# One exponential for each score bank, and score matmuls that wait bank by bank, in a conditioned transformer layer on eight cores

## The chip, the cores and the metric

The kernel runs on the 8 cores of one Trainium2 chip. Every core takes two of the 16 batch elements and all the weights, and no core talks to another. The time is that of the slowest core, in device microseconds. A core has these engines, each with a queue of its own: PE is TensorE (matmuls; PEld are its weight loads), ACT is ScalarE, DVE is VectorE, POOL is GpSimd and SP issues DMAs. They are coupled by semaphores only: an instruction waits until a count is reached, and everything behind it on its engine waits with it.

## What is computed

A layer with 16 heads of 32, D = 512, T = 512, FFN 2048, all in float32, with a condition that shifts and scales both normalisations. Cut to what matters:

```python
xn = modulate(layernorm(x), shift_a, scale_a)
q, k, v = (xn @ wq + bq), (xn @ wk + bk), (xn @ wv + bv)      # split in heads
scores = einsum('bhqd,bhkd->bhqk', q, k) / sqrt(hd)
out = einsum('bhqk,bhkd->bhqd', softmax(scores), v)
x = x + (out @ wo + bo)
h = gelu(modulate(layernorm(x), shift_f, scale_f) @ w1 + b1)
x = x + (h @ w2 + b2)
```

## The kernel before

A pass over one batch element has 64 slots (`tau`), and three passes overlap the work of neighbouring batch elements. What every engine does in which slot is written out by hand in tables (`UNITS`, `TURNS`, `ADD_AT`, `COPY_AT` and so on); each engine's queue is in that order.

Attention runs by heads in pairs. For each pair of heads (`hp`) and each tile of 128 keys (`kt`) there is one step `m`, every second slot, 64 steps in all. A step is:

- TensorE computes two transposed score tiles (keys on partitions, 512 queries on the free axis), one for each head, into the two PSUM banks `ST[0]` and `ST[1]`, which lie side by side as `st_pair` (L547). Row 96 of the operand carries the negated row maximum, so that the exponential needs no bias.
- ScalarE takes the exponential of both banks in one instruction of 1024 elements a partition, into the two slots of a ring `probs` (L797).
- TensorE multiplies older slots of the ring with V (`attend`, L490, for every second step two steps at once), and GpSimd adds pairs of slots (`add_pair`, L1133), whose sums TensorE then reduces over the keys (`add_keys`, L505).
- TensorE computes two score tiles of a later head the other way round (queries on partitions, L561) into `s_pair`, and VectorE takes their row maxima (`neg_max`, L973). Those are turned (L573), copied by ScalarE (`rows`, L780) and sent by DMA into row 96.

Between the steps TensorE does the projections (L454, L464, and L407 for the output projection), the transposes of normalised rows (L587) and, from slot 56 of the last pass on, the first matmul of the FFN (`up`, L522). ScalarE copies projections (`staging`, L720), modulated rows (`xt` and `f_mod`, L750, L758), the attention output (`heads_raw`, L734; `attnT`, L743), and rounds weights. After the attention TensorE runs `up` and `down` (L522, L641) in turn up to the end, with Gelu on ScalarE (L847).

The semaphores around the change: `st_ready` counts the score matmuls of L547 (two for each step), `full_done` counts exponentials (one for each step), `av_done` counts attends and `x_added`, `y_added` GpSimd's sums, which free a slot of the ring. Before step `m`, TensorE waits once, for `full_done` to reach `m`, and then issues both matmuls. ScalarE waits for `st_ready` to reach `2m + 2`, then for the ring, and takes the exponential.

Of the kernel before, what the change touches and what calls it, by code (L numbers as in the profile page):

```python
# [36 lines left out]
def r(ap):  # L37

    return ap.bitcast(F32R)
# [8 lines left out]
def conditioned_layer(nc, x, condT_in, vecs, wq, wk, wv, wo, bo, wt_attn, wt_ffn, w1, w2, b2, out):  # L48
    NB, T, D = x.shape
# [112 lines left out]
    with ExitStack() as whole:  # L162
# [259 lines left out]
        with nc.Block() as block:  # L422
            @block.tensor
            def _(pe):
# [51 lines left out]
                def attend(quad):  # L476

                    for hp, kt in PAIRS[2 * quad:2 * quad + 2]:
                        bb, g = hp // 8, hp % 8 // 2
                        wait(pe, full_done, pair_step(hp, kt) + 1)  # L480
                        if kt == 0:
                            wait(pe, u_copied, hp - 1)
                        if (hp, kt) == (0, 0):
                            wait(pe, mod_summed, 3)
                        if g % 2 == 0 and kt % 2 == 0:
                            wait(pe, v_copied, 4 * bb + g + kt // 2 + 1)
                    for hp, kt in PAIRS[2 * quad:2 * quad + 2]:
                        for e in range(2):
                            q, m = 2 * (hp % 2) + e, pair_step(hp, kt)
                            last = pe.matmul(U[HD * q:HD * (q + 1), :], v_op[:, kt, (2 * hp + e) % NH, :],  # L490
                                             probs[:, 2 * (m % PRING) + e, :], start=(kt == 0), stop=(kt == TT - 1))
                    last.then_inc(av_done, 1)
# [38 lines left out]
                def one_pass(b, live):  # L531
                    if b == 0:
                        pe.wait_ge(ones_done, 2)
                    for tau in range(64):
                        t, s = tau // SUB, tau % SUB
                        if 0 in live and tau % 2 == 0:
                            m = 32 * b + tau // 2
                            hp, kt = PAIRS[m]

                            if m == 0:  # L540
                                pe.wait_ge(max_done, SUB * HG - 2)
                            wait(pe, full_done, m)
                            if kt == 0:
                                wait(pe, neg_landed[hp % 2], DMA * (hp // 2 + 1))
                            for e in range(2):
                                h = (2 * hp + e) % RING
                                pe.matmul(ST[e][:], r(stack[0:97, 1, h, kt * P:(kt + 1) * P]),  # L547
                                          r(stack[0:97, 0, h, :]), start=True, stop=True).then_inc(st_ready, 1)
                            if m % 2 == 1 and m >= 3:
                                attend((m - 3) // 2)  # L550
                            if 2 * m in SUMS_AT:
                                add_keys(*SUMS_AT[2 * m])
                        rel, h = (t + 4) // NH, (t + 4) % NH
                        if rel in live and tau % 2 == 0:

                            pair = (SUB * h + s) // 2
                            if s == 0:
                                wait(pe, stack_landed[h % RING], 3 * DMA * (2 * (b + rel) + h // RING + 1))
                            for e in range(2):
                                wait(pe, max_done, 64 * (b + rel) + 2 * pair + e - (3 if b == -1 else 1))  # L560
                                pe.matmul(s_banks(b + rel, pair)[0][e][:], r(stack[0:96, 0, h % RING, (s + e) * P:(s + e + 1) * P]),  # L561
                                          r(stack[0:96, 1, h % RING, :]), start=True, stop=True).then_inc(s_ready, 1)
                        for i, (in_pass, _, _, _, slots, _) in enumerate(UNITS):
                            for part, slot in enumerate(slots):
                                if (in_pass, slot) == (b, tau):
                                    project(i, part)
                        for i, (when, kind, rel, n) in enumerate(TURNS):
                            if when != tau or rel not in live or (kind == "x" and b == -1):
                                continue
                            if kind == "neg":  # L570
                                wait(pe, max_done, 64 * (b + rel) + 8 * n + 8)
                                wait(pe, *turn_bank_freed(64 * b + when))
                                pe.transpose(TR[0:2 * TT, 0:P], neg_max[:, n % 2].rearrange("p h q -> p (h q)"),  # L573
                                             ident[:]).then_inc(neg_turned, 1)
                            else:
                                rows_done, rows_of, turned = ((z_done, xz, x_turned) if kind == "x"
                                                              else (fz_done, zrows, f_turned))
                                wait(pe, rows_done, TT * (b + rel + 1))
                                bank = f_bank(n) if kind == "f" else TR
                                if bank is TR:  # L580
                                    wait(pe, *turn_bank_freed(64 * b + when))
                                    wait(pe, mod_summed, 4)
                                else:
                                    wait(pe, res_done, TT)
                                    wait(pe, ft_copied, n - 1)
                                for q in range(TT):
                                    last = pe.transpose(bank[:, q * P:(q + 1) * P], rows_of[:, q, n * P:(n + 1) * P], ident[:])  # L587
                                last.then_inc(turned, 1)
                        if (b, tau) in CONDITION_AT:
                            h = CONDITION_AT[b, tau]  # L590
                            if h == 0:
                                pe.wait_ge(neg_copied, 3)
                            else:
                                pe.wait_ge(mod_summed, 2)
                            for k in range(KD):
                                condition(1, h, k)
                        if (b, tau) in T_TURN_AT:
                            turn_condition(1, T_TURN_AT[b, tau])
                        for when in (tau, tau + 0.5):
                            if b == NB - 1 and when in UP_AT:  # L600
                                up(*UP_AT[when])
# [28 lines left out]
                def down(i):  # L630
# [1 line left out]
                    wait(pe, hid_lo, i + 1)  # L632
                    fw_split(pe, 2 * i + 1)
                    if i == 0:
                        wait(pe, full_done, 32 * NB)
                        wait(pe, max_done, 64 * NB)
                    for q in range(TT):
                        if c == 0 and b:
# [42 lines left out]
            def _(act):  # L681
# [86 lines left out]
                def one_pass(b, live):  # L768
                    if b == 0:
                        act.wait_ge(t_ready, 2)  # L770
                    for tau in range(64):
# [14 lines left out]
                        if 0 in live and tau % 2 == 0:  # L786

                            m = 32 * b + tau // 2
                            mine = slice(2 * (m % PRING), 2 * (m % PRING) + 2)
                            wait(act, st_ready, 2 * m + 2)  # L790
                            if m == 2:
                                act.wait_ge(w_lo_done, len(W_PIECES) - W_FIRST - 2)
                            if m >= PRING:
                                hp, kt = PAIRS[m - PRING]
                                wait(act, av_done, (m - PRING) // 2 + 1)
                                added(act, hp, kt // 2)
                            act.activation(probs[:, mine, :], st_pair[:], ACT.Exp, scale=SCALE).then_inc(full_done, 1)  # L797
                        for when, kind, rel, n in TURNS:
                            if kind == "x" and b >= 0 and when + 1 == tau and rel in live:
                                modulate_rows(b + rel, n)  # L800
# [292 lines left out]
            def _(pool):  # L1093
# [32 lines left out]
                def add_pair(hp, part):  # L1126

                    g, y = hp // 2, hp % 2
                    first, second = pair_step(hp, 2 * part), pair_step(hp, 2 * part + 1)
                    wait(pool, full_done, second + 1)  # L1130
                    wait(pool, sums_done, 2 * g - 1 + part if not y else 2 * g + part)
                    for e in range(2):
                        pool.tensor_tensor(y_sums[:, e, :] if y else x_sums[:, part, e, :],  # L1133
                                           probs[:, 2 * (first % PRING) + e, :], probs[:, 2 * (second % PRING) + e, :],
                                           ALU.add).then_inc(y_added if y else x_added, 1)
# [202 lines left out]
```

## Time and profile before

| | us |
|---|---|
| median of 3 runs | 450.7 (449.55 to 450.75) |
| the profiled execution | 449.96 |
| its span, first to last instruction, slowest core | 448.4 |
| spans of the 8 cores | 444.0 to 448.4 |
| TensorE busy | 422.3 |
| ScalarE busy | 186.5 |

The span is what a trace shows; the device time is 1.6 us longer. Busy TensorE time is that of its matmuls with modelled ends, so a pair of matmuls overlaps in the rows, and the start of a matmul says more than its end. In a timeline row stand the start, the time that the merged instructions span, engine, line, operation, what is written and read, shapes and count, and in brackets the idle time of the engine before it with the one that ended it.

### The profile page before, as it was taken

Reading aid. Unit: us, or ns where it says so; the run is one execution under the profiler, and the core shown is the slowest. Engines: PE = TensorE matmul, PEld = TensorE weight load, DVE = VectorE, ACT = ScalarE, POOL = GpSimd, SP = SyncE. Lnnn points to the kernel's source line nnn. Section 1 sums busy time; section 2 is a strip of 40 time slices with the busy share of each in tenths; the row PEclk is TensorE's granted clock in tenths of the full one; section 3 lists DMA queues with packets and bytes.
Section 4 is the critical chain, followed back from the end, with each engine's and each line's share of the span. In section 5 each row is a group of like instructions: output and inputs, shape, how many; then the busy total and the mean of one; then the engine's idle time right before and its main releaser. Section 6 shows DMA issues by size and latency. Waiting matters only on the chain.

```text
span 448.4 us, 7206 instructions; the slowest of 8 cores (444.0 to 448.4 us)
## 1 busy us (share of the span) xinstructions
PE 422.3 (94%) x2098; PEld 295.0 (66%) x2098; DVE 265.7 (59%) x416; ACT 186.5 (42%) x267; POOL 136.7 (30%) x114
## 2 busy tenths in 40 slices
PE   5889979998999999999976999999999999999996
PEld 5667746652464656666623458888888888888885
DVE  4468526668485757576494778644525775554413
ACT  1262336656355454453447674221234633333310
POOL 4035137644334255642254520500322111110000
PEclk9999999999999999999989899999999999999999
DMA  6957565504233251403323133521212452321002
GB/s 152 332 176 173 146 158 135 130 17 93 50 72 71 65 174 33 110 0 74 94 72 117 48 102 117 204 73 48 94 48 94 142 189 95 94 94 48 1 1 94
DMA packets 23350, 45.14 MB, mean 101 GB/s; under 512 B 3472, under 2 KB 3600, under 8 KB 23312
## 3 DMA queue, kind: packets, MB, share of 16 engines
q1 hardware_dynamic: 23312, 44.68, 35.3%
q8 instruction: 19, 0.31, 0.3%
q14 instruction: 19, 0.16, 0.1%
HBM read 29.92 MB, written 2.10 MB: 71 GB/s over the span
## 4 chain that ended last, share of the span: by engine, by line
PE 76%; DVE 5%; DMA 5%; issue 5%; ACT 4%; SPq 3%; ACTq 0%; DVEq 0%
PE ps L522 19%; PE st_pair L641 10%; PE s_pair L641 9%; PE ps L454 7%; PE s_pair L561 6%; PE ps L490 6%; PE st_pair L547 6%; PE ps L407 5%; PE ps L464 4%; DMA wt_raw_attn<-wt_attn 3%; PE ps L505 2%; SPq L1239 2%; DMA stack<-staging_second 2%; ACT probs L797 1%; DVE neg_max L973 1%
## 5 line engine op out<-in xcount | busy, mean ns | idle before, releaser
L973 DVE TENSOR_REDUCE neg_max<-s_pair 128x1 f32<-128x512 f32 x120 | 77.0, 684 | 54.3 <-PE s_pair L561 53.8
L797 ACT ACTIVATE probs<-st_pair 128x1024 f32<-128x1024 f32 x64 | 65.4, 1022 | 62.3 <-PE st_pair L547 62.2
L1133 POOL TENSOR_TENSOR x_sums<-probs 128x512 f32<-128x512 f32 x32 | 41.7, 1322 | 107.0 <-ACT probs L797 98.5
L1067 DVE CAST hid<-hid_full 128x512 fp32r<-128x512 f32 x32 | 15.1, 472 | 59.9 <-PE s_pair L641 57.5
L847 ACT ACTIVATE hid_full<-ps,vec 128x512 f32<-128x512 f32 x32 | 21.9, 685 | 66.3 <-PE ps L522 64.1
L641 PE MATMUL st_pair<-w_ring,hid 128*128 128x512 f32 x192 | 48.9, 390 | 0.0
L641 PE MATMUL s_pair<-w_ring,hid 128*128 128x512 f32 x192 | 48.7, 389 | 0.0
L522 PE MATMUL ps<-xnT,w_ring 128*128 128x512 f32 x192 | 47.8, 396 | 0.3 <-ACT hid_full L847 0.3
L547 PE MATMUL st_pair<-stack 97*128 97x512 f32 x128 | 43.0, 418 | 4.7 <-ACT probs L797 4.4
L522 PE MATMUL ps<-attnT,w_ring 128*128 128x512 f32 x192 | 46.1, 389 | 0.0
L1133 POOL TENSOR_TENSOR y_sums<-probs 128x512 f32<-128x512 f32 x32 | 41.1, 1305 | 16.3 <-ACT probs L797 9.9
L561 PEld LDWEIGHTS s_pair<-stack 96*128 96x128 f32 x120 | 19.6, 189 | 40.0 <-issue 38.5
L561 PE MATMUL s_pair<-stack 96*128 96x512 f32 x120 | 43.3, 436 | 2.6 <-DVE neg_max L973 2.1
L522 PEld LDWEIGHTS ps<-xnT,w_ring 128*128 128x128 f32 x192 | 35.7, 189 | 11.8 <-issue 4.6
L641 PEld LDWEIGHTS st_pair<-w_ring,hid 128*128 128x128 f32 x192 | 36.0, 188 | 8.3 <-issue 0.8
L641 PEld LDWEIGHTS s_pair<-w_ring,hid 128*128 128x128 f32 x192 | 36.0, 188 | 7.5
L522 PEld LDWEIGHTS ps<-attnT,w_ring 128*128 128x128 f32 x192 | 36.1, 188 | 7.5
L490 PE MATMUL ps<-probs,v_op 128*32 128x512 f32 x256 | 36.7, 618 | 0.2 <-issue 0.2
L547 PEld LDWEIGHTS st_pair<-stack 97*128 97x128 f32 x128 | 21.7, 192 | 13.1 <-issue 9.8
L944 DVE RECIPROCAL recip<-ps 128x128 f32<-128x128 f32 x32 | 28.9, 930 | 0.5 <-PE ps L505 0.5
L1069 DVE TENSOR_TENSOR hid<-hid_full,hid 128x512 fp32r<-128x512 f32 x32 | 24.3, 761 | 3.7 <-DVE hid L1067 0.5
L694 ACT ACTIVATE w_ring<-raw_high 128x512 fp32r<-128x512 f32 x30 | 18.3, 624 | 14.7 <-PE s_pair L641 14.7
(141 smaller groups left out, 564.4 us busy)
## 6 DMA issues: line engine op xcount, KB each, us to landing
stack<-staging SPq DMA_DIRECT2D x84, 128.0 KB, 2.4
raw<-w SPq DMA_DIRECT2D x32, 256.0 KB, 2.7
raw_high<-w SPq DMA_DIRECT2D x32, 256.0 KB, 2.8
wt_raw_attn<-wt_attn SPq DMA_DIRECT2D x4, 512.0 KB, 11.4
xz<-x_part SPq DMA_DIRECT2D x2, 1024.0 KB, 9.3
wt_raw_ffn<-wt_ffn SPq DMA_DIRECT2D x4, 512.0 KB, 7.5
stack<-staging_second SPq DMA_DIRECT2D x12, 128.0 KB, 4.8
xz<-x_part SPq DMA_DIRECT2D x2, 512.0 KB, 6.4
```

Source lines behind the costliest of these rows:

```text
L407: last = pe.matmul(bank[:], r(attnT[:, a, g, n * P:(n + 1) * P]), r(w_o[:, c, g, :]), start=(m == 0), stop=(m == 11))
L454: last = pe.matmul(bank[:], r(w_at[kind][:, a, part, n * P:(n + 1) * P]), r(lnT[bb][:, c, part, :]), start=(part == 0 and j == 0), stop=(p ...
L490: last = pe.matmul(U[HD * q:HD * (q + 1), :], v_op[:, kt, (2 * hp + e) % NH, :], probs[:, 2 * (m % PRING) + e, :], start=(kt == 0), stop=( ...
L522: last = pe.matmul(HB[i % 2][:], r(w1_ring[:, i % FRING, a, k, :]), r(fnT[b][:, d, k, :]), start=(k == 0 and j == 0), stop=(k == KD - 1 an ...
L547: pe.matmul(ST[e][:], r(stack[0:97, 1, h, kt * P:(kt + 1) * P]), r(stack[0:97, 0, h, :]), start=True, stop=True).then_inc(st_ready, 1)
L561: pe.matmul(s_banks(b + rel, pair)[0][e][:], r(stack[0:96, 0, h % RING, (s + e) * P:(s + e + 1) * P]), r(stack[0:96, 1, h % RING, :]), sta ...
L641: last = pe.matmul(ACC[q][:], r(hid[:, 2 * (i % 2) + a, q * P:(q + 1) * P]), r(w2_ring[:, i % FRING, d, :]), start=(c == 0 and j == 0), st ...
L797: act.activation(probs[:, mine, :], st_pair[:], ACT.Exp, scale=SCALE).then_inc(full_done, 1)
L944: dve.reciprocal(recip[:, c], SUM[:, c]).then_inc(recip_done, 1)
L973: dve.tensor_reduce(neg_max[:, h // 2 % 2, h % 2, s + e:s + e + 1], s_banks(bb, (SUB * h + s) // 2)[1][:, e, :], AX.X, ALU.max, negate=Tru ...
L1069: dve.tensor_tensor(r(hid[:, 2 * (i % 2) + LO, :]), hid_full[:, i % 2, :], hid[:, 2 * (i % 2) + HI, :], ALU.subtract).then_inc(hid_lo, 1)
L1133: pool.tensor_tensor(y_sums[:, e, :] if y else x_sums[:, part, e, :], probs[:, 2 * (first % PRING) + e, :], probs[:, 2 * (second % PRING) ...
```

## The change

The exponential of a step is taken in two instructions of 512 elements, one for each bank. Each waits for the score matmul of its own bank, and each raises `full_done`, which therefore counts two for each step. On TensorE the wait for `full_done` moves into the loop over the two banks: the matmul into `ST[0]` waits for the first half of the step before, the one into `ST[1]` for the second half. The wait for the maxima's row (`neg_landed`) now stands ahead of it. All other waits on `full_done` have their counts doubled and wait for the same work as before. The first wait of ScalarE, ahead of the ring's waits, is for the first bank only, and is repeated in the loop.

```diff
@@ tensor: attend @@
-                        wait(pe, full_done, pair_step(hp, kt) + 1)
+                        wait(pe, full_done, 2 * (pair_step(hp, kt) + 1))
@@ tensor: one_pass @@
-                            wait(pe, full_done, m)
                             if kt == 0:
                                 wait(pe, neg_landed[hp % 2], DMA * (hp // 2 + 1))
                             for e in range(2):
                                 h = (2 * hp + e) % RING
+                                wait(pe, full_done, 2 * m - 1 + e)
                                 pe.matmul(ST[e][:], r(stack[0:97, 1, h, kt * P:(kt + 1) * P]),
                                           r(stack[0:97, 0, h, :]), start=True, stop=True).then_inc(st_ready, 1)
@@ tensor: down @@
-                        wait(pe, full_done, 32 * NB)
+                        wait(pe, full_done, 64 * NB)
@@ scalar: one_pass @@
                             m = 32 * b + tau // 2
-                            mine = slice(2 * (m % PRING), 2 * (m % PRING) + 2)
-                            wait(act, st_ready, 2 * m + 2)
+                            wait(act, st_ready, 2 * m + 1)
...
-                            act.activation(probs[:, mine, :], st_pair[:], ACT.Exp, scale=SCALE).then_inc(full_done, 1)
+                            for e in range(2):
+                                wait(act, st_ready, 2 * m + e + 1)
+                                act.activation(probs[:, 2 * (m % PRING) + e, :], ST[e][:], ACT.Exp, scale=SCALE).then_inc(full_done, 1)
@@ gpsimd: add_pair @@
-                    wait(pool, full_done, second + 1)
+                    wait(pool, full_done, 2 * (second + 1))
```

TensorE's queue around the score matmuls at 102.29 us of the trace, before:

```order
L547 MATMUL st_pair<-stack 128x512 [waits full_done,neg_landed0]
L547 MATMUL st_pair<-stack 128x512
L561 MATMUL s_pair<-stack 128x512 [waits stack_landed3,max_done]
L561 MATMUL s_pair<-stack 128x512 [waits max_done]
L547 MATMUL st_pair<-stack 128x512 [waits full_done]
L547 MATMUL st_pair<-stack 128x512
L490 MATMUL ps<-probs,v_op 32x512 [waits full_done]
```

The same place of TensorE's queue with the change:

```order
L547 MATMUL st_pair<-stack 128x512 [waits neg_landed0,full_done]
L547 MATMUL st_pair<-stack 128x512 [waits full_done]
L561 MATMUL s_pair<-stack 128x512 [waits stack_landed3,max_done]
L561 MATMUL s_pair<-stack 128x512 [waits max_done]
L547 MATMUL st_pair<-stack 128x512 [waits full_done] x2
L490 MATMUL ps<-probs,v_op 32x512 [waits full_done]
```

No matmul has moved; each second L547 now has a wait of its own, and the order of the two waits of the first has turned round.

ScalarE's queue from 117.6 us of the trace on, before (a projection copy, the exponential, the copy of the attention output, the copy of the maxima, the next exponential):

```order
L720 ACTIVATE staging<-ps,vec 128x512 [waits qk_ready,stack_landed4,stack_landed5,stack_landed6,stack_landed7]
L797 ACTIVATE probs<-st_pair 128x1024 [waits st_ready,av_done,x_added]
L734 ACTIVATE heads_raw<-ps 64x512 [waits av_done]
L780 ACTIVATE rows<-ps 8x128 [waits neg_turned,neg_landed0]
L797 ACTIVATE probs<-st_pair 128x1024 [waits st_ready,av_done,y_added]
```

The same place of ScalarE's queue with the change:

```order
L720 ACTIVATE staging<-ps,vec 128x512 [waits qk_ready,stack_landed4,stack_landed5,stack_landed6,stack_landed7]
L798 ACTIVATE probs<-st_pair 128x512 [waits st_ready,av_done,x_added]
L798 ACTIVATE probs<-st_pair 128x512 [waits st_ready]
L734 ACTIVATE heads_raw<-ps 64x512 [waits av_done]
L780 ACTIVATE rows<-ps 8x128 [waits neg_turned,neg_landed0]
L798 ACTIVATE probs<-st_pair 128x512 [waits st_ready,av_done,y_added]
L798 ACTIVATE probs<-st_pair 128x512 [waits st_ready]
```

Each exponential has become two in the same place; the copies behind it stand behind both.

## Rows read from the trace of the kernel before

**Rows 1.** The page: head and busy us (share of the span) xinstructions.

```profile
span 448.4 us, 7206 instructions; the slowest of 8 cores (444.0 to 448.4 us)
...
PE 422.3 (94%) x2098; PEld 295.0 (66%) x2098; DVE 265.7 (59%) x416; ACT 186.5 (42%) x267; POOL 136.7 (30%) x114
```

**Rows 2.** Waits of TensorE: us in total, times, longest us.

```profile
PE st_pair L547 <- ACT probs L797: 4.4, 5, 1.8
```

**Rows 3.** The page's groups: count | busy us, mean ns | idle before, releaser.

```profile
L797 ACT ACTIVATE probs<-st_pair 128x1024 f32<-128x1024 f32 x64 | 65.4, 1022 | 62.3 <-PE st_pair L547 62.2
```

**Rows 4.** Groups of ScalarE's instructions by shape, columns as in rows 3.

```profile
L720 ACT ACTIVATE staging<-ps,vec 128x512 fp32r<-128x512 f32 x14 | 9.6, 686 | 22.4 <-PE ps L454 16.3 <-DMA stack<-staging_second 6.1
...
L727 ACT ACTIVATE v_op<-ps 128x512 f32<-128x512 f32 x8 | 4.8, 596 | 5.5 <-PE ps L464 5.5
```

**Rows 5.** Timeline from 101 to 109 us: start us, us, instruction.

```profile
102.29 0.70 PE L547 MATMUL st_pair<-stack 97*128 97x512 f32 x2 [0.91 <-ACT probs L797]
...
106.40 0.72 ACT L743 ACTIVATE attnT<-heads_raw,vec 128x512 fp32r<-128x512 f32 x1 [1.95 <-DVE heads_raw L950]
...
107.03 1.00 ACT L797 ACTIVATE probs<-st_pair 128x1024 f32<-128x1024 f32 x1
...
108.18 0.70 PE L547 MATMUL st_pair<-stack 97*128 97x512 f32 x2 [0.34 <-ACT probs L797]
```

**Rows 6.** Timeline from 137 to 146 us.

```profile
137.60 0.63 PE L547 MATMUL st_pair<-stack 97*128 97x512 f32 x2
...
138.07 0.62 PE L561 MATMUL s_pair<-stack 96*128 96x512 f32 x2
...
138.44 1.03 ACT L797 ACTIVATE probs<-st_pair 128x1024 f32<-128x1024 f32 x1 [2.47 <-PE st_pair L547]
138.53 0.84 PE L454 MATMUL ps<-xnT,w_k 128*128 128x512 f32 x3
...
139.71 0.70 PE L547 MATMUL st_pair<-stack 97*128 97x512 f32 x2 [0.34 <-ACT probs L797]
...
144.87 1.39 PE L454 MATMUL ps<-xnT,w_q 128*128 128x512 f32 x5 [0.56 <-ACT rows L780]
```

**Rows 7.** The chain that ended last, 86 to 124 us: waits on ScalarE's queue.

```profile
87.25 0.02 ACTq L45
...
87.30 0.02 ACTq L45
```

**Rows 8.** Timeline from 86 to 95 us.

```profile
89.36 0.63 PE L587 MATMUL ps<-ident,xz 128*128 128x128 f32 x4 [0.30 <-ACT xt L750]
```

**Rows 9.** Timeline from 116 to 121 us.

```profile
120.25 0.94 PE L454 MATMUL ps<-xnT,w_q 128*128 128x512 f32 x3 [0.74 <-ACT rows L780]
```

**Rows 10.** Timeline from 238 to 247 us.

```profile
244.74 1.01 ACT L797 ACTIVATE probs<-st_pair 128x1024 f32<-128x1024 f32 x1
...
245.89 1.09 PE L547 MATMUL st_pair<-stack 97*128 97x512 f32 x2 [1.83 <-ACT probs L797]
```

**Rows 11.** Timeline from 254 to 263 us.

```profile
255.60 0.70 PE L547 MATMUL st_pair<-stack 97*128 97x512 f32 x2
...
261.92 1.40 PE L522 MATMUL ps<-xnT,w_ring 128*128 128x512 f32 x5 [0.34 <-ACT hid_full L847]
```

**Rows 12.** Engines by stretch: us; busy (x) of PE, PEld, DVE, ACT, POOL; PEclk; DMA.

```profile
244.00:248.00 4.00, 2.17 (x11) 0.60 (x10) 1.83 (x4) 3.82 (x7) 0.00 (x0) 0.75 0.16 61
```

**Rows 13.** Timeline of core 3, 242 to 244 and 253 to 259 us.

```profile
243.16 0.70 PE L547 MATMUL st_pair<-stack 97*128 97x512 f32 x2 [1.82 <-ACT probs L797]
...
257.65 1.62 PE L522 MATMUL ps<-xnT,w_ring 128*128 128x512 f32 x6 [0.34 <-ACT hid_full L847]
```

**Rows 14.** Cores: span and mean granted clock.

```profile
core 3: 444.0 us, clock 1.000
...
core 7: 446.7 us, clock 0.984
```

## The prediction

> **What bounds the kernel now.** I read the page first. TensorE is busy 94% of the 448.4 us, ScalarE 42% [rows 1]. So a ScalarE edit can pay only where TensorE stands still for it. The waits view gives that directly: TensorE's transposed score matmuls (L547) waited for the exponentials (L797) 4.4 us in 5 places [rows 2]. That is the whole visible target, about 1% of the time, and it is the first bound on a gain. ScalarE itself waited 62.2 us for those matmuls before its 64 exponentials [rows 3]: in most steps the exponential is released by TensorE and is finished long before TensorE asks for it. After about 262 us TensorE streams matmuls without exponentials, so whatever TensorE gains by 262 us is kept to the end. The stretches before that I read in the timeline one by one, asking where TensorE (or an engine that TensorE then waits for) is released by an exponential.
>
> **The change, part by part.**
>
> *The price of an exponential.* One exponential of both banks takes 1022 ns [rows 3]. A plain copy of 128x512 from a PSUM bank takes 596 ns [rows 4]. The difference, 426 ns for 512 elements, is 0.83 ns for one, so the fixed part is 169 ns and a half exponential should take 596 ns. The other bound is the 686 ns of an ACTIVATE of that size whose bias comes from a tile [rows 4]; the exponential has none, so I take 596 and keep 686 for the range. ScalarE starts an instruction about 0.09 us before the one ahead has ended: the attnT row starts at 106.40 and lasts 0.72 us, and the exponential starts at 107.03 [rows 5]. Two halves in a row are then 2 x 0.60 - 0.09 = 1.10 us against 1.02 us: 0.08 us more of ScalarE in each of 64 steps.
>
> *When the pair is finished, where TensorE releases it.* Before, the exponential starts 0.21 us after the end of the second score matmul (137.60 + 0.63, then 138.44) [rows 6]. Now its first half needs the first matmul alone. The two matmuls span 0.63 us and are 0.24 us apart, so the first ends at 0.39. ScalarE gets one more wait ahead of the first half; its queue takes 0.05 us for one (87.25 to 87.30) [rows 7]. First half: 0.39 + 0.21 + 0.05 = 0.65 us after the first matmul starts, ended at 1.25. Second half: starts 0.50 later, ends at 1.75. Before, the pair ended at 0.84 + 1.03 = 1.87. So the pair is finished 0.12 us earlier, and its first half 0.62 us earlier.
>
> *When ScalarE is behind.* The start doesn't move. The first half ends 0.43 us earlier than the pair did, the second 0.08 us later. TensorE's second score matmul came 0.31 us after its first anyway, so it loses nothing and gains about 0.23 us if both were held up.
>
> *TensorE's added wait.* Each step has one more wait, between the two score matmuls. Behind it stand the attend or sum matmuls of the step and the query-major score matmuls (L561). Where nothing is late it must cost between 0 and 0.05 us. The L561 pairs have had such a wait between them all along, and in a dense stream one takes 0.62 us (138.07) where the L547 pair ahead of it, without that wait, takes 0.63 [rows 6]. I take 0 and keep 64 x 0.01 = 0.6 us for the range. GpSimd's adds wait for both halves, so they start 0.12 us earlier or 0.08 later; what they hold up (the sum matmuls) is in no row a wait of TensorE.
>
> *The sum, site by site, in the order of the trace.*
> - TensorE waits for a ScalarE copy that sits behind an exponential: the transposes at 89.36 wait for xt L750 [rows 8], and the same pattern stands once more behind the next such copy. The exponential ahead was released by TensorE: 2 x 0.12 = +0.24.
> - 102.29: TensorE waited 0.91 us for an exponential. It will now wait some 0.45 us less, but VectorE is what the next steps need: the attnT copy at 106.40 waits for VectorE 1.95 us and it leads to the next exponential [rows 5]. I count 0.
> - 108.18: exponential at 107.03, start set by ScalarE. +0.23 [rows 5].
> - 120.25: TensorE waits for the rows copy (L780), which is queued behind an exponential whose start ScalarE sets: -0.08 [rows 9].
> - 139.71: the exponential starts at 138.44 and holds up the pair. Now the halves end at 138.85 and 139.35. The last projection matmul leaves TensorE free at about 139.21; the second score matmul starts 0.15 us after the second half, at 139.50, where it started at 139.71 + 0.31 = 140.02: +0.52 [rows 6].
> - 144.87: as 120.25, but the exponential ahead waited for TensorE, so it is finished earlier: +0.12. The same pattern stands once more, a batch step later: +0.12 [rows 6].
> - 245.89: two exponentials, the second at 244.74, sit in a chain of ScalarE work. The first makes the second start 0.08 late. The second half then ends at 244.82 + 1.10 = 245.92, and the second score matmul starts at 246.07. It started between 246.2 and 246.35 (the pair spans 1.09 us here, part of it at the lower clock): +0.2 [rows 10].
> - 255.60 to 261.92: the last steps. The pair at 255.60 starts up to 0.15 earlier and its second matmul 0.23; its exponential then finishes 0.23 + 0.1 = 0.33 earlier, and behind it ScalarE works back to back up to the Gelu that releases L522 at 261.92: +0.33 [rows 11].
>
> Sum: 0.24 + 0 + 0.23 - 0.08 + 0.52 + 0.24 + 0.2 + 0.33 = 1.68 us, say **1.7 us**. The profiled execution took 449.96 us, 448.4 of them span; it becomes 448.3. The median of the runs shown, 450.7, is 0.7 above the profiled one; taken from the median I forecast **449.0 us**.
>
> *A rule of the Trainium skill.* ScalarE is busy 3.82 of 4.00 us in the stretch from 244 to 248 [rows 12], and 42% overall. The Trainium skill (Perfetto Trace Analysis, Optimizing Scalar/DVE Operations) says that grouping into larger operations helps where the engine is saturated, and that breaking them up may help where it isn't but causes bubbles elsewhere. By the first half of that rule the stretch from 238 to 250 should lose; by the second the others should gain. The Trainium skill (ScalarE: Activation LUTs, What ACT_TABLE_LOAD costs) prices an ACTIVATE with an immediate bias at 186 ns + 0.833 ns an element with 93 ns of overlap; by it a pair would cost 0.09 us more instead of 0.08, and the sum would move by less than 0.1 us.
>
> **The rivals.**
> - *The halves are dear, or a later wait eats the gain.* With 686 ns for a half, a pair takes 1.28 us: the sites where TensorE releases the exponential turn from +0.12 to -0.06 each (4 x -0.06), 120.25 becomes -0.25, 139.71 +0.34, 108.18 +0.05, 245.89 -0.05, the end +0.15: together about 0. With cheap halves but the two large terms (0.52 and 0.33) swallowed by a neighbour as at 102.29, 0.85 us is left. Time: 449.8 to 450.7. For it: VectorE is the one waited for near 102, 228 and 238. Against: TensorE is dense behind 139.71. This is also the case in which the change does what it says and changes nothing.
> - *A clock dip goes away.* TensorE's granted clock is 0.75 of full from 244 to 248 on the slowest core, a mean of its two levels, 2.4 and 1.2 GHz [rows 12], around the stall that ends at 245.89; core 3 kept 1.000 in the mean [rows 14]. From that score matmul to L522 the slowest core took 261.92 - 245.89 = 16.03 us, core 3 took 257.65 - 243.16 = 14.49 [rows 10, 11, 13]. So a dip costs 1.54 us there. If a stall that is 0.3 us shorter is enough to spare it, the time is 449.0 - 1.5 = 447.5. For it: whether a core dips differs from core to core with nearly the same stalls. Against: the stall is still over 1.5 us.
> - *Slower: more of the lower clock.* The same mechanism the other way. TensorE now pauses inside more pairs and its idle time moves. Core 7 had a mean clock of 0.984 [rows 14], so more of the lower clock than on the slowest core exists with this program. Two more dips of 1.54 us on the slowest core give 449.0 + 3.1 = 452.1; it decides from the point where more than one more dip (1.7 us gained against 1.54 lost) falls on the core that ends last. Nothing in the trace speaks for it apart from that spread.
>
> **How the numbers follow.** Forecast 0.52, its own range 448.2 to 449.9 (the terms by half as much again or half as much); halves dear or gain swallowed 0.29; dip spared 0.12; more dips 0.07. A measurement here tells about 0.3%, or 1.35 us, from no change: 449.35. Of the forecast's 0.52 some 0.38 lies below that, of the swallowed case 0.04, of the dip spared all 0.12: faster 0.54. Of the last case 0.05 is slower by more than 0.3%; the rest, 0.41, is no change. The range takes in the dip spared and the zero of the dear halves with their spread: 447.2 to 451.2.
>
> **What would show it.** In the profile after: 128 exponentials of 128x512 at about 596 ns; L547's wait for them down from 4.4 to about 2 us; ScalarE's busy time up by about 11 us by the records but its work hardly later; the stall at 139.71 gone; the up matmul that starts at 261.92 starting near 260.2, with the same time from there to the end. A half of 680 ns or more, or an L547 pair that has grown in steps that never waited, would prove the forecast wrong; so would a first arrival at L522 that is 1.7 us earlier with an end that isn't.

## The result, and the profile after

| | before | with the change |
|---|---|---|
| median, us | 450.5 (20 runs) | 448.83 (20 runs) |
| ratio | | 0.997 (0.9957 to 0.9983) |
| the profiled execution | 449.96, span 448.4 | 449.01, span 447.4 |

The forecast was 449.0 us, a gain of 1.7 us; the medians differ by 1.7 us, and the ratio, which compares the two kernels' runs, says 1.35 us (0.8 to 1.9). The chip has a second, slower state, in which three of the 20 runs of before fell (475 to 501 us): the ratio and the mean spans below leave such runs out, and without them the median of before is 449.98 us and the medians differ by 1.15 us. The gain is right at the 0.3% that can be told from no change.

A second number is used below, because it is steadier than the time of the slowest core: the mean span of all 8 cores over the runs, 444.41 us with the change. In the first group of experiments the kernel before had 445.84 us and the change 444.40 us, 1.44 us less. From the spread of the runs, a difference between a kernel and the one before it is uncertain in it by 0.3 to 0.4 us (95%).

The page of the changed kernel, lines as in [rows 1, 3]:

```profile
span 447.4 us, 7461 instructions; the slowest of 8 cores (442.0 to 447.4 us)
...
PE 423.8 (95%) x2098; PEld 298.4 (67%) x2098; DVE 263.0 (59%) x416; ACT 190.3 (43%) x331; POOL 136.2 (30%) x114
...
L798 ACT ACTIVATE probs<-st_pair 128x512 f32<-128x512 f32 x128 | 69.2, 594 | 55.0 <-PE st_pair L547 54.4
```

A half exponential takes 594 ns (596 forecast from the copy in [rows 4]). All 128 cover 69.2 us against 65.4 us: 0.06 us more for a step. TensorE's waits, as in [rows 2] (us in total, times, longest):

```profile
PE st_pair L547 <- ACT probs L798: 2.5, 3, 1.7
```

4.4 us in 5 places have become 2.5 in 3. The stretch of [rows 6], now:

```profile
137.82 0.63 PE L547 MATMUL st_pair<-stack 97*128 97x512 f32 x2
...
138.49 1.08 ACT L798 ACTIVATE probs<-st_pair 128x512 f32<-128x512 f32 x2 [2.45 <-PE st_pair L547]
...
138.76 0.85 PE L454 MATMUL ps<-xnT,w_k 128*128 128x512 f32 x3
...
139.46 0.73 PE L547 MATMUL st_pair<-stack 97*128 97x512 f32 x2
...
144.24 0.26 ACT L780 ACTIVATE rows<-ps 8x128 fp32r<-8x128 f32 x1 [0.19 <-PE ps L573]
144.65 1.62 PE L454 MATMUL ps<-xnT,w_q 128*128 128x512 f32 x6 [0.56 <-ACT rows L780]
```

The first half starts 0.67 us after the pair's first matmul (0.65 forecast; it was 0.84), the two halves are done at 139.57 instead of 139.47 although this core started the step 0.22 us later, and the wait before 139.46 is gone from the row. At 144.65 TensorE still stands 0.56 us, exactly as before. The row of L780 says why: it now waits 0.19 us for L573, the transpose of the maxima, and is no longer held up by the work queued ahead of it on ScalarE (the exponential and the copy L734).

The stretch of [rows 5] and the last steps, as in [rows 10, 11]:

```profile
102.04 0.95 PE L547 MATMUL st_pair<-stack 97*128 97x512 f32 x2 [0.30 <-ACT probs L798]
...
106.48 0.72 ACT L743 ACTIVATE attnT<-heads_raw,vec 128x512 fp32r<-128x512 f32 x1 [1.74 <-DVE heads_raw L951]
107.11 1.06 ACT L798 ACTIVATE probs<-st_pair 128x512 f32<-128x512 f32 x2
...
107.98 0.81 PE L547 MATMUL st_pair<-stack 97*128 97x512 f32 x2
```

```profile
240.81 0.96 PE L547 MATMUL st_pair<-stack 97*128 97x512 f32 x2 [0.47 <-ACT probs L798]
241.04 0.63 ACT L699 ACTIVATE w_ring<-raw 128x512 fp32r<-128x512 f32 x1
...
244.35 1.06 ACT L798 ACTIVATE probs<-st_pair 128x512 f32<-128x512 f32 x2
...
245.07 0.95 PE L547 MATMUL st_pair<-stack 97*128 97x512 f32 x2 [1.73 <-ACT probs L798]
...
261.06 1.15 PE L522 MATMUL ps<-xnT,w_ring 128*128 128x512 f32 x4 [0.21 <-ACT hid_full L848]
```

A pair that waited bank by bank spans 0.95 us instead of 0.70: its first matmul starts early and its second waits for the other half. The stall before 245.07 is 1.73 us and was 1.83.

Two more things that the prediction named. ScalarE's busy time went up by 3.8 us and not by about 11: the records of two halves in a row overlap, and the page counts such time once (128 x 594 ns are 76.0 us, and it has 69.2). And L522 behind the first Gelu starts at 261.06 on the slowest core and not near 260.2; this core came to step 3 0.7 us later than the slowest core before did, so counted from step 3 it is 1.53 us earlier, and the time from there to the end is the same as before (186.4 against 186.5 us).

**Where on the way the time goes.** To see that without the spread of the first 60 us (in the trace of before the cores come to step 3 between 60.0 and 63.8 us) I took from each trace the start of the second L547 of a step, counted from that of step 3, and the median of the 8 cores. The table shows the difference to the trace of before, in us; step 53 stands at 220 to 224 us, ahead of the stretches of lower clock near 228 and 245 us. The last column is the mean core span less that of the kernel before in the same group.

| kernel | step 11 | 18 | 26 | 27 | 35 | 53 | mean core span |
|---|---|---|---|---|---|---|---|
| the change, first trace | -0.29 | -0.55 | -0.50 | -1.03 | -1.12 | -1.19 | |
| e1, the change again | -0.29 | -0.55 | -0.50 | -1.03 | -1.13 | -1.21 | -1.44 |
| e2, TensorE waits for both | -0.17 | -0.44 | -0.40 | -0.53 | -0.70 | -0.78 | -0.74 |
| e3, ScalarE waits for both | +0.08 | -0.09 | -0.05 | -0.40 | -0.48 | -0.54 | -0.54 |
| e4, halves alone | +0.18 | +0.02 | +0.11 | +0.16 | +0.12 | +0.12 | +0.20 |
| e5, a wait between | 0.00 | 0.00 | -0.02 | -0.01 | +0.05 | -0.01 | -0.27 |
| e6, dear halves | +0.24 | +0.36 | +0.56 | +0.21 | +0.25 | +0.29 | +1.27 |
| e7, one wait less | -0.34 | -0.74 | -0.69 | -1.25 | -1.36 | -1.44 | -1.51 |
| e8, and rounding early | -0.34 | -0.73 | -0.70 | -1.25 | -1.36 | -1.44 | -2.94 |
| e9, step 26 only | 0.00 | +0.01 | +0.01 | -0.55 | -0.62 | -0.54 | -0.58 |
| e10, twelve steps only | -0.17 | -0.55 | -0.44 | -1.01 | -0.59 | -0.68 | -0.92 |
| e11, before, rounding early | +0.01 | +0.02 | +0.02 | +0.02 | +0.05 | -0.03 | -1.51 |
| e12, twelve steps and early | -0.17 | -0.56 | -0.38 | -0.96 | -0.82 | -0.90 | -2.42 |

Two traces of the change agree to 0.02 us up to step 53, and e7 and e8, which are one program up to there, to 0.01. But e10 and e12 are one program up to there too, and they differ by up to 0.07 us up to step 34 and by 0.2 from step 35 on: there single cores come 1 to 2 us late in several traces. So a tenth is real where a second trace bears it out, and behind step 34 of a single trace about 0.2 is open.

### The profile page after: what moved, and what is told of

Read it like the earlier page. It is cut to its first block, busy times and chain, and to the rows that moved or that the text cites. A ratio compares the mean times of both kernels' runs of the same rounds, so it can differ in the third digit from the quotient of the medians.

```text
span 447.4 us, 7461 instructions; the slowest of 8 cores (442.0 to 447.4 us)
## 1 busy us (share of the span) xinstructions
PE 423.8 (95%) x2098; PEld 298.4 (67%) x2098; DVE 263.0 (59%) x416; ACT 190.3 (43%) x331; POOL 136.2 (30%) x114
## 4 chain that ended last, share of the span: by engine, by line
PE 79%; DVE 5%; DMA 5%; issue 4%; SPq 3%; ACT 3%; ACTq 0%; DVEq 0%
PE ps L522 20%; PE st_pair L641 10%; PE s_pair L641 9%; PE s_pair L561 7%; PE ps L454 7%; PE ps L490 6%; PE st_pair L547 5%; PE ps L407 5%; PE ps L464 4%; DMA wt_raw_attn<-wt_attn 3%; PE ps L505 3%; SPq L1240 2%; DMA stack<-staging_second 2%; DVE neg_max L974 1%; ACT probs L798 1%
## 5 line engine op out<-in xcount | busy, mean ns | idle before, releaser
L798 ACT ACTIVATE probs<-st_pair 128x512 f32<-128x512 f32 x128 | 69.2, 594 | 55.0 <-PE st_pair L547 54.4
L522 PE MATMUL ps<-xnT,w_ring 128*128 128x512 f32 x192 | 48.7, 402 | 0.2 <-ACT hid_full L848 0.2
L522 PE MATMUL ps<-attnT,w_ring 128*128 128x512 f32 x192 | 46.1, 389 | 0.0
L547 PE MATMUL st_pair<-stack 97*128 97x512 f32 x128 | 43.1, 414 | 3.0 <-ACT probs L798 2.5
L522 PEld LDWEIGHTS ps<-xnT,w_ring 128*128 128x128 f32 x192 | 36.3, 192 | 11.3 <-issue 4.0
L522 PEld LDWEIGHTS ps<-attnT,w_ring 128*128 128x128 f32 x192 | 36.1, 188 | 7.5
L547 PEld LDWEIGHTS st_pair<-stack 97*128 97x128 f32 x128 | 22.6, 193 | 10.9 <-issue 7.3
```

Source lines behind the costliest of these rows:

```text
L522: last = pe.matmul(HB[i % 2][:], r(w1_ring[:, i % FRING, a, k, :]), r(fnT[b][:, d, k, :]), start=(k == 0 and j == 0), stop=(k == KD - 1 an ...
L798: act.activation(probs[:, 2 * (m % PRING) + e, :], ST[e][:], ACT.Exp, scale=SCALE).then_inc(full_done, 1)
```

## The experiments

### Which of the two waits earns it (e1 to e4)

The theory (A): two things pay, each by its own amount, the earlier start of the first half and TensorE's release by the first half. The rival (B): only the earlier start counts.

**e1**, the change again, beside the next three on one chip.

> The change as it is, as the yardstick for the three beside it. Both theories: 1.3 to 1.7 us faster than before. From step 3 to the up matmul behind the last exponential (L522) the mean of the cores should be about 1.65 us shorter than before, as in the first trace of the change.

Measured: 0.9968 (0.9953 to 0.9983), mean core span -1.44 us. From step 3 to the L522 that waits for the first Gelu the trace is 2.82 us shorter in the median of the cores and 2.2 in their mean, more than expected; up to step 53 it is level with the first trace, and behind that only 3 and 4 of its 8 cores show the two stretches of lower clock, against 6 and 6 in the trace of before.

**e2**, TensorE waits for both halves before it issues either score matmul:

```diff
+                            wait(pe, full_done, 2 * m)
...
-                                wait(pe, full_done, 2 * m - 1 + e)
```

> Two exponentials for each step, the first released by the first score matmul; but TensorE waits for both before it issues either score matmul of the next step. Theory A (TensorE's bank-by-bank wait is worth 0.31 us at each place where an exponential holds it up, the earlier start 0.12): the stalls before L547 come back, and of the 1.65 us some 0.6 to 0.9 are left over: 0.8 to 1.1 us slower than the change. Theory B (what counts is that ScalarE starts earlier): as fast as the change within 0.3 us.

Measured: 0.9984 (0.9968 to 1.0), mean core span -0.74 us, 0.7 us behind the change, a little less than the 0.8 to 1.1 expected. The place of [rows 6] in it:

```profile
137.76 0.63 PE L547 MATMUL st_pair<-stack 97*128 97x512 f32 x2
...
138.42 1.09 ACT L798 ACTIVATE probs<-st_pair 128x512 f32<-128x512 f32 x2 [2.45 <-PE st_pair L547]
...
139.76 0.70 PE L547 MATMUL st_pair<-stack 97*128 97x512 f32 x2 [0.20 <-ACT probs L798]
```

The pair is finished 0.12 us earlier after the score matmuls than before (1.75 us after 137.76, against 1.87), as forecast, and TensorE waits for it again. B falls.

**e3**, ScalarE waits for both score matmuls before the first half, TensorE waits bank by bank:

```diff
-                            wait(act, st_ready, 2 * m + 1)
+                            wait(act, st_ready, 2 * m + 2)
...
-                                wait(act, st_ready, 2 * m + e + 1)
```

> Two exponentials for each step, both behind a wait for both score matmuls, as before; TensorE waits bank by bank. Theory A: where TensorE releases the exponential the pair ends about 0.08 us later than before instead of 0.12 us earlier, yet the first half still ends 0.43 us earlier than the pair did; about 0.5 to 0.8 us are lost against the change. Theory B: nearly all of the gain is lost, 1.2 us or more slower than the change.

Measured: 0.998 (0.9959 to 1.0001), mean core span -0.54 us, 0.86 us behind the change (0.67 at step 53), a little more than the 0.5 to 0.8 of theory A and less than the 1.2 of theory B. At step 27, where TensorE's release decides, it gains 0.35 us on its own (from -0.05 to -0.40); at step 11, where a copy behind the exponential decides, it loses 0.08.

**e4**, both waits for both banks: only the second instruction is left.

> Two exponentials for each step, but both waits are for both banks, on ScalarE and on TensorE: only the price of the second instruction is left. Both theories: slower than before, by 0.08 us at each of about eight places where an exponential is waited for, 0.4 to 0.8 us, and 1.9 to 2.4 us slower than the change. If it is within 0.2 us of before, the second instruction is free; if it is over 1.5 us slower than before, halves cost more than their durations say.

Measured: 0.9998 (0.9978 to 1.0017), mean core span +0.20 us, +0.12 at step 53. So the split itself costs 0.1 to 0.2 us by these two numbers, and by the second it can't be told from nothing; 0.4 to 0.8 was expected. In most of the 64 steps nobody waits for the 0.07 us. Against e4, the earlier start (e2) is worth 0.90 us up to step 53, the release of TensorE (e3) 0.66, and both together 1.33: they overlap by 0.2 us, where a stall is used up by either.

### The prices in the prediction (e5 to e7)

**e5**, the kernel before with one more, always met wait between the two score matmuls:

```diff
                                 h = (2 * hp + e) % RING
+                                if e:
+                                    wait(pe, full_done, m)
```

> The kernel before, with one more wait between the two score matmuls of each step (the same one that already stands ahead of the first, so it is always met): 64 more waits on TensorE, nothing else. Prediction's value: no change, core spans within 0.1 us of before in the mean. Its range's end: 64 x 0.01 = 0.6 us longer. Rival (a wait between two matmuls keeps the second weight load back by 0.1 us): 2 us or more.

Measured: 0.9995 (0.9977 to 1.0014); no step up to 53 moves by more than 0.05 us. TensorE's added wait is free where it is met. The mean core span is 0.27 us shorter than before, which is within the noise of that number.

**e6**, the change with a bias column in both exponentials:

```diff
-..., ST[e][:], ACT.Exp, scale=SCALE).then_inc(full_done, 1)
+..., ST[e][:], ACT.Exp, scale=SCALE, bias=minus_half[:, 0:1]).then_inc(full_done, 1)
```

> The change, with a bias column (-0.5 for every score, which leaves the softmax as it is) in both exponentials, so that a half takes about 0.09 us longer: some 684 ns instead of 594. The prediction's rival of dear halves, now as a run: the gain of 1.44 us in the mean core span goes nearly to zero (0 to 0.3 us of it left). If more than 0.7 us is left, the price of a half matters less than the places where it was counted; if it is slower than before by over 0.4 us, it matters more.

Measured: 1.0036 (1.0016 to 1.0056), mean core span +1.27 us: 2.7 us behind the change for 89 ns more in each half.

```profile
L798 ACT ACTIVATE probs<-st_pair,minus_half 128x512 f32<-128x512 f32 x128 | 80.9, 683 | 51.8 <-PE st_pair L547 49.4 <-POOL y_sums L1134 1.9
```

Up to step 53 it is 0.29 us behind before, where the prediction's sum for it comes to about 0.1; from there to the end it loses another microsecond, where ScalarE works almost without a pause. The clock isn't the reason: two cores kept the full clock and took 36.84 and 36.85 us from step 53 to the L522 behind the first Gelu, against 35.62 for the one such core of e7. (On four other cores the lower clock near step 60 lasted twice as long as in the change, 6.8 us against 3.4, and that comes on top there.) So the price of a half matters more than I had it, and the change is faster only because that price is 594 ns.

**e7**, the change without ScalarE's repeated wait:

```diff
-                                wait(act, st_ready, 2 * m + e + 1)
+                                if e:
+                                    wait(act, st_ready, 2 * m + 2)
```

> The change without ScalarE's second wait for the first score matmul, which repeats the one ahead of the ring's waits. Where TensorE releases the exponential both halves start 0.05 us earlier; at the places where that counts (about five) 0.1 to 0.3 us of the mean core span. If it changes nothing (under 0.05 us), a wait that is met costs ScalarE nothing there.

Measured: 0.9972 (0.9955 to 0.999), mean core span -1.51 us; up to step 53 -1.44 against -1.21 for the change. In steps where TensorE releases the exponential the first half starts 0.61 us after the pair's first matmul instead of 0.66. One wait less is worth 0.23 us, within the 0.1 to 0.3 expected, though the spans alone (0.07 us better) couldn't show it.

### The stall that was left, and the clock (e8, e11)

In these two kernels the added lines of code turn L547 into L548; the exponential is L800 in e8 and L798 in e11. **e8** is e7 with the rounding of the first FFN weight piece (L699, 0.63 us, at 241.04 in the trace of the change) moved on ScalarE from slot 52 to slot 49. VectorE's half of the split stays where it was:

```diff
         FW_SPLIT_AT = {52: 0, 57: 2, 58: 1, 60: 3, 62: 4}
+        FW_ROUND_AT = {49: 0, 57: 2, 58: 1, 60: 3, 62: 4}
...
-                        if b == NB - 1 and tau in FW_SPLIT_AT:
-                            round_first_fw(FW_SPLIT_AT[tau])
+                        if b == NB - 1 and tau in FW_ROUND_AT:
+                            round_first_fw(FW_ROUND_AT[tau])
```

> As the run before it, and the rounding of the first FFN weight piece (0.62 us of ScalarE) is taken out of the chain of ScalarE work that leads to the exponential of step 59 and put three slots earlier, where ScalarE idles. If that chain is the bound there, as the prediction had it, the score matmuls of step 60 start 0.5 us earlier and 0.4 to 0.6 us of the mean core span go. If VectorE or the FFN's start is the bound behind it, nothing is left of it at the first L522 behind the last exponential.

Measured: 0.9941 (0.9921 to 0.9962), mean core span -2.94 us, 1.4 us better than e7 where 0.4 to 0.6 was expected.

```profile
241.42 1.06 ACT L800 ACTIVATE probs<-st_pair 128x512 f32<-128x512 f32 x2
...
242.14 0.95 PE L548 MATMUL st_pair<-stack 97*128 97x512 f32 x2 [1.21 <-ACT probs L800]
```

The stall ahead of step 60 is 1.21 us against 1.73. That is the 0.5 us, and cores at full clock show it alone: 35.09 and 35.10 us from step 53 to the L522 behind the first Gelu, against 35.62 in e7. The rest is clock: around step 60 the lower clock was granted on 7 of 8 cores in the traces of the change and of e7, and on 1 of 8 here. One such stretch costs 1.0 to 1.1 us of that way (36.68 and 36.63 us on two cores of the change that had it alone, 35.61 to 35.63 at full clock), which over 6 cores of 8 is 0.8 us in the mean. The mean granted clock of all runs says the same: 0.9933 here and 0.9917 in e7.

**e11**, the same edit on the kernel before.

> The kernel before with the rounding of the first FFN weight piece three slots earlier and nothing else. If that edit and the split add up, 1.2 to 1.5 us below before in the mean core span (what it gave on top of the change), and the second stretch of lower clock, around the exponential of step 59, is gone on most cores. If the shorter stall alone is worth it, 0.5 us and the same stretches as before.

Measured: 0.9959 (0.9944 to 0.9973), mean core span -1.51 us, as much as the whole change brings. No core of 8 shows the lower clock there, and the mean granted clock of all runs is 0.9935 against 0.9913. The stretch near 228 us stays, on 6 of 8 cores as before. Core 0, in stretches as in [rows 12]:

```profile
245.67 0.70 PE L548 MATMUL st_pair<-stack 97*128 97x512 f32 x2 [1.30 <-ACT probs L798]
```

```profile
240.00:244.00 4.00, 2.71 (x19) 1.17 (x18) 1.97 (x3) 3.73 (x7) 0.83 (x1) 1.00 0.64 176
244.00:248.00 4.00, 2.70 (x17) 1.20 (x16) 1.83 (x4) 3.91 (x6) 0.00 (x0) 1.00 0.13 50
```

At the same place the kernel before had 0.75 of full clock [rows 12] behind a stall of 1.83 us [rows 10]. The two edits add up: -1.51 (e7) and -1.51 (e11) make -3.0, and e8 has -2.94.

### Is it all in a few steps (e9, e10, e12)

A set `SPLIT` of steps gets halves and bank-by-bank waits, the others are as before:

```diff
+        def fulls(m):
+            return m + sum(1 for k in SPLIT if k < m)
...
+                                if e == 0:
+                                    wait(pe, full_done, fulls(m) - (m - 1 in SPLIT))
+                                elif m - 1 in SPLIT:
+                                    wait(pe, full_done, fulls(m))
```

**e9**, step 26 only.

> Only the exponential of step 26 is split (the one at 138.4 us that held TensorE up at 139.71), with TensorE's two waits of step 27 bank by bank; the other 63 steps are as before. Prediction's term: TensorE reaches step 27 0.52 us earlier than before, with nothing changed up to step 26. What is then left of it at step 53 tells whether that gain is kept: 0.4 to 0.5 us if TensorE is the bound from there on, about 0 if a neighbour swallows it.

Measured: nothing up to step 26 (0.01 us), -0.55 at step 27, and still -0.54 at step 53. Mean core span -0.59 us; ratio 0.9991 (0.9974 to 1.0008), which doesn't show it. One step of 64 carries more than a third of the gain, and the forecast for it was 0.52.

**e10**, the twelve steps that the prediction and the first trace name.

> Split and bank-by-bank waits only in the steps 10, 11, 14, 15, 16, 26, 34, 58, 59, 61, 62, 63, whose exponential something waits for; the other 52 are as before. If the gain sits in those steps alone: up to step 53 the 1.2 us of the change and 0.1 to 0.2 more (the dearer pairs at step 20 and elsewhere are gone, and one wait is less), mean core span 1.4 to 1.8 us below before. If it comes from the earlier ends all along, less than 0.8 us.

Measured: 0.9974 (0.9955 to 0.9993), mean core span -0.92 us. Up to step 27 it is level with the change (-1.01 against -1.03), and at step 32 still (-0.94 against -0.95); then it loses 0.24 us by step 34, and e12, the same program up to there, has the same -0.7 at step 34. At step 53 it has -0.68 and e12 -0.90, instead of the 1.3 expected. So the earlier ends of steps that nobody seemed to wait for matter too, between steps 32 and 34. What they release there wasn't tried.

**e12**, those twelve steps and the early rounding.

> Both: the split in the twelve steps only, and the early rounding. 0.1 to 0.4 us below the run with the early rounding and all steps split, whose ratio was 0.994; if the extra ScalarE time of the other 52 steps costs nothing, the same as that.

Measured: 0.9937 (0.9916 to 0.9957) in 6 runs, mean core span -2.42 us. The ratio is that of e8 within the intervals; by step 53 (-0.90 against -1.44) and, just outside the noise, by the mean core span e8 is the better kernel. Both are faster than the kernel before and than the change.

## Why the prediction was right, and where it wasn't

**What bounds the kernel.** TensorE; the target was its 4.4 us of waits and the copies behind exponentials. Shown: at step 53 the halves alone give +0.12 us, and with the two releases -1.2.

**The price of a half**: 596 ns forecast, 594 measured. **The start of the first half**: 0.65 us forecast, 0.67 measured. **The added wait on TensorE at nothing**: shown by e5. **ScalarE's added wait at 0.05 us**: the wait taken out in e7 starts the first half 0.05 us earlier and gives 0.23 us over about five places, which agrees.

**The sum, term by term**, in steps of the table (medians of the first trace of the change, to a tenth or so):
- 89.36 and the one behind it, +0.24: -0.29 at step 11. Right.
- 102.29 and 108.18 together, 0 + 0.23: from -0.29 to -0.55. Right in the sum. At step 16 the trace had 0.63 and gave 0.08 back by step 18; 102.29 was indeed eaten in large part.
- 120.25, -0.08: from -0.55 at step 18 to -0.47 at step 21. Right.
- 139.71, +0.52: -0.53, and -0.55 alone in e9. Right, and kept.
- **144.87 and the one like it (169.05, between steps 36 and 37), +0.12 each: nothing.** From step 28 (-0.96) to step 34 (-0.95) nothing is gained. At the second place the L454 started 2.95 us after the pair of step 36 before (169.05 after 166.10), and starts 2.96 after it with the change (168.65 after 165.69). The step that failed is that TensorE, because it waits for the rows copy, gains what the exponential ahead of the copy gains. The copy had a second releaser that was just as late, the transpose L573, as three more rows of the timeline of before show: the transpose ends at 144.31, the copy L734 ahead of it on ScalarE at 144.39. With the change the row of L780 names the transpose, and it does so at the second place too.

```profile
143.80 0.59 ACT L734 ACTIVATE heads_raw<-ps 64x512 f32<-64x512 f32 x1
...
144.04 0.27 PE L573 MATMUL ps<-ident,neg_max 128*8 128x128 f32 x1
...
144.47 0.27 ACT L780 ACTIVATE rows<-ps 8x128 fp32r<-8x128 f32 x1
```

- **Stalls that I left out.** Between steps 34 and 35 another 0.17 us was won, at a stall of the kind of 139.71 whose row says nothing of a releaser. And the wait of 1.00 us before 241.79, which the prediction doesn't name, gave 0.35 us at step 59; by step 60 0.10 of it was gone again. Its row before (with the change it is the one at 240.81 above, with 0.47):

```profile
241.79 0.70 PE L547 MATMUL st_pair<-stack 97*128 97x512 f32 x2 [1.00 <-ACT probs L797]
```

- 245.89, +0.2: with the 0.35 just named, -1.27 at step 58 has become -1.52 at step 60: +0.25 for both. Right in size in these medians, by another way: the pair of step 60 starts 1.73 us late instead of 1.83.
- The end, +0.33: from -1.42 at step 61 to -1.77 at the L522 that waits for the first Gelu. Right in these medians.
- **What the last two terms leave out.** They were read from a core with the lower clock around step 60, and so are most cores behind the medians. On cores that kept the full clock, the way from step 53 to that L522 took 35.64 and 35.72 us before and 35.61 to 35.63 with the change (five cores of two traces): of the 0.53 us at most 0.1 is there. They reach step 60 0.1 to 0.2 us earlier, and by step 61 0.08 at most is left. On cores with both stretches of lower clock 37.88 to 37.96 us became 37.16 to 37.43. Why the gain stays only there is open.

The terms that failed, 0.24 us too much, and those left out, about as much too little, cancelled, which was luck. The forecast of 1.7 us stands beside 1.77 up to that L522 in the trace, 1.44 us in mean core spans and 1.35 (0.8 to 1.9) in the ratio. That the time came within 0.2 us of 449.0 was luck too: the forecast started from 450.7, which is 0.7 us above the 449.98 given with the result, and it took off more than the runs show.

**The rivals.** *Halves dear or gain swallowed*: I priced dear halves at about no gain. That price was wrong: e6 is 0.36% slower than before. This, more than the clock, was the way to a slower kernel, and the point from which it decides lies between 594 and 683 ns for a half. *A dip goes away* and *more of the lower clock*: the mean granted clock over all cores and runs is 0.991 before and 0.991 and 0.992 with the change, so neither happened. But my ground against the first, that the stall is still over 1.5 us, agrees with what followed: with the change the stall went from 1.83 to 1.73 us and the lower clock stayed, with e8 and e11 it went to 1.21 and 1.30 and the lower clock was gone from 15 of 16 cores. That the length of this stall alone decides isn't shown: all 8 cores had this stall before (1.81 to 1.83 us) and two of them kept the full clock, with the change one and, in e1, four did.

**The Trainium skill.** The Trainium skill (Perfetto Trace Analysis, Optimizing Scalar/DVE Operations) says that breaking instructions up may help where ScalarE isn't saturated but causes bubbles on other engines, and that grouping can help where it is saturated. Up to step 53 the trace agrees with the advice to break up, with 1.2 us. In the stretch from 240 to 248 us, where ScalarE is busy 3.8 to 3.9 of 4.0 us, breaking up lost nothing as long as a half cost 594 ns (on cores at full clock 0 to 0.1 us was gained from step 53 to the L522 behind the first Gelu); with 683 ns (e6) it lost 1.2 us on that way. By the Trainium skill (ScalarE: Activation LUTs, What ACT_TABLE_LOAD costs) 186 ns and 0.833 ns an element give an estimate of 613 ns for a half; the trace has 594.

## What to carry to other kernels

Look for the steps in which the producer of the next one really stands, and price the split there: a half result that is ready 0.4 us sooner is worth all it can only where both the reader's wait and the writer's wait are split (at step 27 0.53 us with both, 0.35 with TensorE's alone and 0.13 with ScalarE's alone), and each extra instruction must be cheap (0.07 us a step was, 0.25 us wasn't). Before counting a gain behind a copy, look for a second releaser that is just as late. And a stall ahead of dense matmuls may cost its length again in clock: moving 0.6 us of rounding out of the chain before one brought 1.5 us, as much as the whole change.

## What the runs showed that I had not expected

- A piece of work moved by three slots removed a whole stretch of lower clock: with a stall of 1.83 or 1.73 us ahead of step 60 it was granted on 6, 7 and 4 of 8 cores (before, the change, e1), with 1.30 and 1.21 us on none and one.
- 89 ns more in a half exponential cost 2.7 us in all, while 0.07 us more of a pair (e4) cost 0.2 us: the price isn't proportional, since slack is used up first.
- Waits that are met are not free on ScalarE when the engine has been released by the one ahead of them: 0.05 us each, 0.23 us in all (e7). On TensorE they were free (e5).
